# Short-axis sums for the layer-norm statistics, and the ELU of one half dealt out anew over three engines

### Which function is being tuned?

```python
def _layernorm(x, axis=-1, eps=1e-05):
    m = jnp.mean(x, axis=axis, keepdims=True)
    v = jnp.var(x, axis=axis, keepdims=True)
    return (x - m) / jnp.sqrt(v + eps)

# second block: two experts per sequence
out = jnp.einsum('ne,end->nd', w_dense, y).reshape(B, S, D)
out = _layer_norm(out + x, gamma, beta)

# third block: graph convolution with a gate, and ELU
gate = jax.nn.sigmoid(jnp.einsum('bnd,de->bne', x, W_t) + b_t)
out = gate * f_hom + (1.0 - gate) * f_het
return jax.nn.elu(out)

# the whole
x = x + _L0_gnn_ref(_layernorm(x), adj, ...)
x = x + _L0_ffn_ref(_layernorm(x), ...)
x = x + _L1_gnn_ref(_layernorm(x), adj, ...)
x = x + _L1_ffn_ref(_layernorm(x), ...)
```

### What was edited?

The buffers of mean and variance get a third column that holds eps, written once at the start by GpSimd. Variance plus eps is then a VectorE sum over two neighbouring columns, and minus the mean is a negated sum over one column, in `ffn0` and in both halves of `gnn1`. In the first half of `gnn1` the minimum moves to ScalarE, as Relu(-o) with an Exp of scale -1 behind it, and the sum of the exponential to `X` moves from GpSimd to VectorE, where the second half has it already. VectorE's write of `o` now waits for the Exp of two sequences earlier.

```diff
-        mv = sb("mv", [P, 4, T, 2])
+        mv = sb("mv", [P, 4, T, 3])
-        mvc = sb("mvc", [P, 4, 2, T, 2])
+        mvc = sb("mvc", [P, 4, 2, T, 3])
...
         def _(gp):
+            gp.memset(mvc[:, :, :, :, 2:3], LN_EPS).then_inc(s_ones, 1)
+            gp.memset(mv[:, :, :, 2:3], LN_EPS).then_inc(s_ones, 1)
...
-                m = n - M_X3
-                if within(n, M_X3, half) and half == 0:
-                    gp.wait_ge(c_exp, m + 1)
-                    gp.wait_ge(c_t2, m + 1)
-                    gp.tensor_tensor(tokens(X, m), tokens(X, m), ee[:, m % 2], ALU.add).then_inc(x3_rdy, 1)
...
                 if within(n, M_X3, half):
+                    if half == 0:
+                        act.wait_ge(c_o, m * 3 + 3)
+                        act.activation(mn[:, m % 2], oo[:, m % 2], ACT.Relu, scale=-1.0).then_inc(c_mn, 1)
                     act.wait_ge(c_mn, m + 1)
                     reused(act, x3_rdy, m, 2)
-                    act.activation(ee[:, m % 2], mn[:, m % 2], ACT.Exp).then_inc(c_exp, 1)
+                    act.activation(ee[:, m % 2], mn[:, m % 2], ACT.Exp, scale=-1.0 if half == 0 else 1.0).then_inc(c_exp, 1)
...
-                    dve.tensor_scalar(nm[:, v], mean_of(mv[:, v]), -1.0, None, ALU.mult).then_inc(f_q, 1)
-                    dve.tensor_scalar(q[:, v, 0], var_of(mv[:, v]), LN_EPS, None, ALU.add).then_inc(f_q, 1)
+                    dve.tensor_reduce(nm[:, v], mv[:, v, :, 0:1], AX.X, ALU.add, negate=True).then_inc(f_q, 1)
+                    dve.tensor_reduce(q[:, v, 0], mv[:, v, :, 1:3], AX.X, ALU.add).then_inc(f_q, 1)
...
-                if within(n, M_X3, half) and half > 0:
+                if within(n, M_X3, half):
                     dve.wait_ge(c_exp, j + 1)
                     dve.wait_ge(c_t2, j + 1)
                     dve.tensor_tensor(tokens(X, j), tokens(X, j), ee[:, j % 2], ALU.add).then_inc(x3_rdy, 1)
...
                     dve.wait_ge(c_o, m * 3 + 2)
+                    reused(dve, c_exp, m, 2)
                     dve.scalar_tensor_tensor(oo[:, m % 2], dd[:, m % 2], 0.5, het[:, m % 4], ALU.mult, ALU.add).then_inc(c_o, 1)
...
-                    dve.tensor_scalar(qc[:, at % 4, kinds].rearrange("p k t -> p (k t)"), stats[:, :, 1:2].rearrange("p a s -> p (a s)"), LN_EPS, None, ALU.add).then_inc(c_q, 1)
-                    dve.tensor_scalar(nmc[:, at % 4, kinds].rearrange("p k t -> p (k t)"), stats[:, :, 0:1].rearrange("p a s -> p (a s)"), -1.0, None, ALU.mult).then_inc(c_q, 1)
+                    dve.tensor_reduce(qc[:, at % 4, kinds].rearrange("p k t -> p (k t)"), stats[:, :, 1:3], AX.X, ALU.add).then_inc(c_q, 1)
+                    dve.tensor_reduce(nmc[:, at % 4, kinds].rearrange("p k t -> p (k t)"), stats[:, :, 0:1], AX.X, ALU.add, negate=True).then_inc(c_q, 1)
                 if mid:
                     dve.wait_ge(c_o, m * 3 + 3)
-                    reused(dve, c_exp, m, 2)
-                    dve.tensor_scalar(mn[:, m % 2], oo[:, m % 2], 0.0, None, ALU.min).then_inc(c_mn, 1)
+                    if half > 0:
+                        dve.tensor_scalar(mn[:, m % 2], oo[:, m % 2], 0.0, None, ALU.min).then_inc(c_mn, 1)
                     dve.scalar_tensor_tensor(tokens(X, m), oo[:, m % 2], 0.0, tokens(X, m), ALU.max, ALU.add).then_inc(c_t2, 1)
```

More of the change, by code:

```diff
@@ L533, in _ @@
             gp.memset(w13T[:, :, :, H:HC * P], 0.0).then_inc(s_w13, 1)
-            gp.wait_ge(s_ones, 8)
+            gp.wait_ge(s_ones, 10)
             gp.memset(pad_row[:], 0.0).then_inc(pad_out, 1)
@@ L874, in held @@
                 dve.memset(hold[:, at:at + 1], 0.0)
-            dve.wait_ge(s_ones, 8)
+            dve.wait_ge(s_ones, 10)
             def var_of(v):
@@ L901, in step @@
                     for t in range(T):
-                        dve.bn_aggr(mv[:, u, t], st[:, u % 2, t]).then_inc(stat, 1)
+                        dve.bn_aggr(mv[:, u, t, 0:2], st[:, u % 2, t]).then_inc(stat, 1)
                 if old:
@@ L1022, in ffn0 @@
                     for t in range(T):
-                        dve.bn_aggr(mv[:, v, t], st[:, v % 2, t]).then_inc(f_st, 1)
+                        dve.bn_aggr(mv[:, v, t, 0:2], st[:, v % 2, t]).then_inc(f_st, 1)
                     dve.wait_ge(f_st, (m + 1) * 2 * T)
-                    dve.tensor_scalar(nm[:, v], mean_of(mv[:, v]), -1.0, None, ALU.mult).then_inc(f_q, 1)
-                    dve.tensor_scalar(q[:, v, 0], var_of(mv[:, v]), LN_EPS, None, ALU.add).then_inc(f_q, 1)
+                    dve.tensor_reduce(nm[:, v], mv[:, v, :, 0:1], AX.X, ALU.add, negate=True).then_inc(f_q, 1)
+                    dve.tensor_reduce(q[:, v, 0], mv[:, v, :, 1:3], AX.X, ALU.add).then_inc(f_q, 1)
             qlinks = [0]
@@ L1238, in gnn1 @@
                     for t in range(T):
-                        dve.bn_aggr(mvc[:, at % 4, 0, t], stc[:, at % 2, 0, t]).then_inc(c_st, 1)
+                        dve.bn_aggr(mvc[:, at % 4, 0, t, 0:2], stc[:, at % 2, 0, t]).then_inc(c_st, 1)
                 if old:
@@ L1250, in gnn1 @@
                     for t in range(T):
-                        dve.bn_aggr(mvc[:, at % 4, 1, t], stc[:, at % 2, 1, t]).then_inc(c_st3, 1)
+                        dve.bn_aggr(mvc[:, at % 4, 1, t, 0:2], stc[:, at % 2, 1, t]).then_inc(c_st3, 1)
                 if mid:
                     dve.wait_ge(c_o, m * 3 + 2)
+                    reused(dve, c_exp, m, 2)
                     dve.scalar_tensor_tensor(oo[:, m % 2], dd[:, m % 2], 0.5, het[:, m % 4], ALU.mult, ALU.add).then_inc(c_o, 1)
```

### Where does the old version spend its time?

One profiled execution on the slowest core, in us unless ns is written; L12 is line 12 of the kernel. 1 busy time (PEld: TensorE's weight loads), 2 busy tenths in 40 slices (PEclk: granted clock), 3 DMA queues, 4 the chain that ended last, 5 costly groups with the idle time before them and its releaser, 6 DMA issues.

```text
span 766.5 us, 20177 instructions
## 1 busy us (share of the span) xinstructions
PE 667.5 (87%) x4984; PEld 612.1 (80%) x4984; DVE 534.3 (70%) x2681; ACT 526.8 (69%) x1262; POOL 543.6 (71%) x790
## 2 busy tenths in 40 slices
PE   4999997999598897973788599999999999999991
PEld 3888887799466686872466499999999999999991
DVE  4777765177889938998598679855555555677774
ACT  2566676689567788564788467677777777777770
POOL 6999987267689745369666767677777777777761
PEclk9999998899899989886899689999999999999996
DMA  6897640575057625320692123233333222466565
GB/s 183 282 285 214 201 151 29 152 220 161 21 132 181 196 70 151 94 70 18 152 255 81 47 77 81 77 88 86 86 87 85 82 81 76 144 188 202 160 179 159
DMA packets 112653, 101.28 MB, mean 132 GB/s; under 512 B 13566, under 2 KB 95107, under 8 KB 112552
## 3 DMA queue, kind: packets, MB, share of 16 engines
q1 hardware_dynamic: 103016, 82.25, 38.8%
q0 software_dynamic: 8672, 17.08, 6.5%
q10 hardware_dynamic: 864, 0.79, 0.3%
HBM read 62.51 MB, written 38.46 MB: 132 GB/s over the span
## 4 chain that ended last, share of the span: by engine, by line
PE 56%; DVE 15%; POOL 13%; issue 6%; ACT 4%; DMA 3%; SPq 2%; ACTq 0%; POOLq 0%; DVEq 0%
PE PS L1622 23%; PE PS L1605 12%; PE PS L1513 5%; PE PS L1525 4%; POOL q L553 3%; POOL xx L566 3%; PE PS L1583 2%; POOL rstd L571 2%; PE PS L1612 2%; DVE AJ L1234 2%; PE PS L1563 2%; DMA out<-th 1%; POOL slots_dram L606 1%; DVE AJ L1247 1%; PE PS L1571 1%
## 5 line engine op out<-in xcount | busy, mean ns | idle before, releaser
L606 POOL DMA_INDIRECT slots_dram<-rows_sb,slot_i x128 | 126.9, 991 | 38.4 <-issue 34.4
L1348 DVE TENSOR_TENSOR xb<-PS,W2b 128x384 f32<-128x384 f32 x142 | 79.0, 556 | 90.4 <-ACT W2b L840 88.1
L1605 PE MATMUL PS<-w2T,xb 128*128 (+1 forms) x852 | 119.5, 276 | 3.5 <-DVE xb L1348 3.4
L1605 PEld LDWEIGHTS PS<-w2T,xb 128*128 128x128 f32 (+1 forms) x852 | 106.8, 192 | 5.2 <-issue 4.8
L1622 PE MATMUL PS<-W2b,yb 128*128 128x128 f32 x852 | 108.0, 277 | 1.2 <-ACT yb L847 1.2
L1622 PE MATMUL PS<-W2b,xbeta 128*128 128x128 f32 x852 | 107.8, 277 | 0.0
L840 ACT ACTIVATE W2b<-PS 128x384 f32<-128x384 f32 x142 | 69.6, 490 | 55.3 <-PE PS L1622 54.2
L1622 PEld LDWEIGHTS PS<-W2b,yb 128*128 128x128 f32 x852 | 102.1, 194 | 1.4 <-issue 1.4
L1622 PEld LDWEIGHTS PS<-W2b,xbeta 128*128 128x128 f32 x852 | 102.1, 194 | 0.0
L651 POOL DMA_INDIRECT y_dram<-b2b,scatter_i x64 | 63.5, 991 | 21.2 <-issue 9.1
L1525 PEld LDWEIGHTS PS<-W2b,gT 128*128 128x128 f32 x512 | 63.7, 197 | 7.2 <-issue 4.6
(11 more groups left out here) (282 smaller groups left out, 1649.9 us busy)
## 6 DMA issues: line engine op xcount, KB each, us to landing
W2b<-slots_dram SPq DMA_DIRECT2D x142, 66.0 KB
AJ<-in_adj SPq DMA_DIRECT2D x32, 256.0 KB, 3.2
adjT_dram<-AT SPq DMA_DIRECT2D x32, 256.0 KB, 3.2
W1b<-in_L_ffn_W SPq DMA_DIRECT2D x64, 128.0 KB, 2.2
W2b<-in_L_ffn_W SPq DMA_DIRECT2D x64, 128.0 KB, 2.4
AT<-adjT_dram SPq DMA_DIRECT2D x32, 256.0 KB, 3.2
xx<-y_dram SPq DMA_DIRECT2D x52, 128.0 KB
X<-in_x SPq DMA_DIRECT2D x32, 128.0 KB, 3.9
```

What stands on the lines that cost most here:

```text
L606: gp.indirect_dma_start(slots_dram, bass.IndirectOffsetOnAxis(ap=slot_i[:, j, k:k + 1].bitcast(mybir.dt.uint32), axis=0), rows_sb[:, j], N ...
L1348: dve.tensor_tensor(hhT[:, v % 2], ps[3 + v % 2][:, 0:HC * P], sg[:, v % 2], ALU.mult).then_inc(e_hh, 1)
L1605: last = pe.matmul(ps[6 + v % 2][:, 0:D], hhT[0:h, v % 2, c * P:(c + 1) * P], w2T[0:h, bass.ds(e_of, 1), c].rearrange("p o d -> p (o d)"), ...
```

### How long did it take before?

| what | before |
| --- | --- |
| median of 3 executions | 765.15 us |
| lowest to highest | 764.7 to 770.19 us |
| the profiled execution | 768.27 us |
| its span | 766.5 us |
| PE busy | 667.5 us (87%) |
| DVE busy | 534.3 us (70%) |
| ACT busy | 526.8 us (69%) |
| POOL busy | 543.6 us (71%) |

### Did it help?

The kernel now needs 0.72% more time.

| what | before | after |
| --- | --- | --- |
| median | 768.75 us (20 executions) | 773.72 us (20 executions) |
| lowest to highest | 762.88 to 773.31 us | 771.01 to 777.24 us |
| span of the profiled execution | 766.5 us | 771.7 us |

The ratio is 1.0072, with a 95% interval of 1.0050 to 1.0094: the change makes the kernel slower by 0.7%, some 5 us. With more executions the kernel before stands at 768.75 us, above the 765.15 us of its first three.

What follows compares the result with a forecast made beforehand. The prediction took VectorE to set the pace in the graph stage's first half, with freed time becoming a wait for ScalarE. About 2 us lost over 16 ticks and about as much returned elsewhere gave 765 us, range 760 to 769.

Steps and rivals of the forecast that it cites:

- The length of a full tick: First half of the graph stage: one tick, start to start of the statistics, goes from 3.52 to 3.65 us.
- the ELU input's place in the tick: First half of the graph stage: the ELU input is written 2.39 us after the statistics began.
- the hop through ScalarE: First half of the graph stage: Relu, Exp and their hand-overs ahead of VectorE's sum take about 0.9 us.
- Over 16 ticks that loses about 2 us: First half of the graph stage: ticks of 3.65 against 3.52 us lose about 2 us over 16 ticks.
- Freed VectorE time: First half: VectorE loses the minimum and a wait of about 0.5 us per tick; this turns into waiting for ScalarE.
- gain by busy time alone: First half: by VectorE's busy time alone a tick would shrink by some 0.3 us, 5 us over 16 ticks.
- Fewer collisions elsewhere return about as much: Normalisation behind the experts and first graph ticks: fewer collisions with GpSimd return about the 2 us lost.
- The way to the other side: First half: Relu, Exp and hand-overs wholly open add 0.5 us in each of 16 ticks, giving 773 us.

Runs made afterwards that it cites:

- the short sums alone: Kernel after the change, with the first half's minimum back on VectorE and its sum to X back on GpSimd, reductions kept: 767.11 us, ratio 0.9992.
- the ELU part alone: Kernel after the change, with the reductions for variance plus eps and minus the mean put back to the old additions and multiplications: 774.33 us, ratio 1.0123.

### Why was the prediction wrong?

The forecast was 765 us and no change, with a range of 760 to 769 us; measured were 773.72 us against 768.75 us, slower by 0.7%. Part of the distance is the level of the kernel before, 3.6 us above the three executions the forecast started from; the rest is the change.

**The main cause.** In the first half of the graph stage VectorE now opens each tick with a sum to `X` that needs Relu and Exp from ScalarE, while the ELU input they work on was written only near the end of VectorE's last tick. VectorE waited 10.1 us for that Exp, in 14 waits. The stretch from the first to the last of the 16 gated differences (VectorE's first step in the gated sum of a sequence, for which TensorE waits) grew by 7.5 us, from 48.69 to 56.19 us. With nothing but the place of that sum moved to the middle of the tick, the wait fell to 1.2 us, the stretch from 56.19 to 46.21 us, and the kernel took 763.90 us, a ratio to the kernel before of 0.9959 (0.9931 to 0.9986).

**The length of a full tick** was forecast at 3.65 us against 3.52 us, from the ELU input's place in the tick, the hop through ScalarE and the sum (its terms add to 3.64). That held, term by term: in the tick shown the input was written 2.37 us after the statistics began (forecast 2.39), the hop took 0.93 us (0.9) and the sum 0.34 us (0.35), 3.64 us in all. The mean of the eight full ticks was 3.67 us.

**"Over 16 ticks that loses about 2 us"** is the step that failed, by size. It laid the 0.13 us of a full tick on all ticks. Only the eight full ones behave so (1.24 us together). The first interval lost 2.74 us: there VectorE waited 2.63 us, behind ScalarE's earlier work, Relu, Exp and the 1.28 us load of ScalarE's table for Exp between them. That load was there before the change too, but the sum that waited for it then stood on GpSimd. The last five intervals, in which no new sequence enters, lost 3.52 us. There VectorE was full before the change (14.61 of 14.61 us) and is not after it (13.85 of 18.13 us), so its own tick no longer sets the pace. The chain of waits shows a ring instead: through ScalarE's program order (projection copies, normalised rows, transposed copy, then Relu and Exp), VectorE's sum and gated difference, and TensorE's matmuls, 3.5 us a tick. In the last of the five, after an interval in which TensorE was busy 2.05 of 3.30 us, its granted clock was 0.51 as well, close to the lower of its two levels (1.2 GHz), where it was 1.00 before the change; its slower matmuls there account for some 1.2 us, by an estimate from the durations at either clock. The forecast followed only VectorE's own path, where it should also have followed what ScalarE does in order ahead of Relu and what stands on VectorE behind the sum.

**Freed VectorE time** was forecast to turn into a wait for ScalarE. That held: variance plus eps fell from 0.69 to 0.15 us, VectorE's busy time over the whole kernel fell from 534.3 to 525.6 us, and the 10.1 us of waits took its place. The forecast's gain by busy time alone, 0.3 us a tick, was there to be had: with the sum in the middle of the tick VectorE was busy throughout and a tick took 3.24 us, against 3.52 us before.

**"Fewer collisions elsewhere return about as much"** failed too. The forecast had no row for its size, and no run shows such a return. Where it was to come from, ahead of the full ticks, the kernel after was no faster: its first gated difference came 2.25 us later than before. With the short sums alone the kernel's ratio was 0.9992 (0.9966 to 1.0018) and the stretch 0.7 us shorter: there the wait for GpSimd's sum moved on to the next operations of VectorE. In the full change that sum is gone from GpSimd, and with it the wait; the time was then lost to the Exp.

**The way to the other side** named in the forecast, Relu and Exp wholly open with 0.5 us more in each of 16 ticks, gave 8 us and a kernel of 773 us. That it came near the measured 773.72 us is luck: the loss was not even over the ticks, the kernel before stood 3.6 us higher than the forecast had it, and the kernel lost 5 us, not 8.

**How the loss is shared.** The two parts of the ELU change can't be priced apart, as four kernels with the short sums show. With the sum to `X` on GpSimd, Relu on ScalarE in place of the minimum on VectorE shortened the stretch by 3.1 us, from 47.96 to 44.91 us, and the kernel with it took 762.99 us, a ratio of 0.9947 (0.9921 to 0.9974). With the sum at the head of VectorE's tick, the same step lengthened the stretch by 3.4 us, from 52.82 to 56.19 us. Moving the sum there cost 4.9 us with the minimum on VectorE and 11.3 us with Relu on ScalarE. So Relu on ScalarE cost time in these runs only where VectorE waited for what follows it.

**Left open.** By the end some 4.5 us of the 9.75 us by which the last gated difference came late were made up; which slack took them in was not tested. Why TensorE's clock fell in the last interval was not tested either. Of the 2.25 us by which the first gated difference came late, 2.05 us were there already at 201.84 us (199.79 before), at VectorE's work late in the second stage, ahead of the ELU that was changed. TensorE's granted clock was 0.81 in the mean from 142 to 160 us, against 0.91 before. In the five other variants of the change the first gated difference lies at 218.35 to 221.57 us, all later than the 217.33 us before, without a pattern by what they changed and from one execution each; its cause stays open.

### What carries over to other kernels?

An operation that waits for another engine belongs at a place in the tick where its input is already there. Here the input came by a hop of two dependent operations on another engine, and the head of the next tick was too early for it; moving the operation a few places down was worth 10 us of the stretch and of the kernel's time. When work moves between engines, count the loop that the move closes, engine by engine in program order, and do it for the ticks that fill and drain the pipeline as well as for the full ones, since other engines set the pace there. A wait for a shared resource that one operation no longer suffers can reappear at the next operation as long as its cause is still there.

### What did the runs show of the hardware?

**Which VectorE operations wait for GpSimd.** Beside GpSimd's sum of 128x256 values, the addition of eps to 128x4 values (TENSOR_SCALAR) took 688 ns before, and 163 ns with the ELU part alone, where GpSimd has no such sum. The reduction in its place took 148 ns with the sum still on GpSimd; in four of its eight full ticks it ran wholly beside that sum. The minimum and the maximum added to `X` then took 420 and 578 ns in the mean instead of 287 and 477 ns. One tick of the kernel with only the short sums, in which reduction and minimum run beside GpSimd's sum:

```profile
242.38 0.89 POOL L625 TENSOR_TENSOR X<-X,AJ 128x256 f32<-128x256 f32 x1
...
242.61 0.15 DVE L1265 TENSOR_REDUCE qc<-mvc 128x4 f32<-128x8 f32 x1
...
242.74 0.68 DVE L1270 TENSOR_SCALAR AJ<-AJ 128x256 f32<-128x256 f32 x1
```

An earlier tick of it, in which the maximum added to `X` does:

```profile
239.08 0.76 POOL L625 TENSOR_TENSOR X<-X,AJ 128x256 f32<-128x256 f32 x1
239.17 0.95 DVE L1271 SCALAR_TENSOR_TENSOR X<-AJ,X 128x256 f32<-128x256 f32 x1
```

The operation with two inputs takes 0.95 us beside GpSimd's sum, where it takes 0.41 us in the tick of the kernel after, without one. The Trainium skill, page "SBUF — State Buffer", section "Who interferes with whom", says that a VectorE instruction with at most one SBUF input and outside its two-port modes does not contend with GpSimd, while one with two SBUF inputs contends with a GpSimd instruction that reads SBUF. The trace agrees on both: 0.15 us for the reduction, 0.95 us for the operation with two inputs. The addition of eps and the minimum have one input and did wait (688 ns and 0.68 us); for them to fit, they would have to run in a two-port mode, and no run here shows the mode.

**The table load.** Relu ran at 222.18 us in the kernel after with no load ahead of it, straight after operations of other kinds, and the load of 1.28 us came between it and Exp, with Exp starting 0.01 us after the load's end. The Trainium skill, page "ScalarE: Activation LUTs", section "Table sets: the hidden batching unit", says that cheap functions such as relu are in every set; the trace agrees, as the one load in this stretch belongs to Exp, and without Relu it stood ahead of Exp all the same (222.47 us, with the minimum back on VectorE).
